# A GRU recurrence: where the biases are added, which state the products read, and where the scan writes

## What was changed

Four edits of the recurrence go together. The biases of r, z and n are added in PSUM by TensorE: six products of the identity with a broadcast column per group of 8 steps, which stand where `gru_unread` products of 256 columns (and one step's HN bias) stood, and six more ahead of the first step; both HN bias products now stand in one step. The sigmoids and the tanh take no bias. The HN products read the finished state h, once, instead of a and b, and so come after the products of a, ahead of those of z. The running operation writes over its own PSUM operand, and the tanh reads its result there.

```diff
@@
+    def gru_add_bias(to, column):
+        nc.tensor.matmul(to, eye, column.to_broadcast([128, 256]), start=False, stop=True, skip_group_check=True)
+
+    def gru_bias(gate, half, group):
+        if gate == 2:
+            gru_add_bias(by_turns(group, half, 1), c("g_bih", 2, 3))
+        else:
+            gru_add_bias(T(group, gate)[:, 256 * half:256 * half + 256], g_bias[:, gate:gate + 1])
+
     def gru_hn_bias(group, half):
-        nc.tensor.matmul(by_turns(group, half, 0), eye, c("g_bhh", 2, 3).to_broadcast([128, 256]), start=False, stop=True, skip_group_check=True)
+        gru_add_bias(by_turns(group, half, 0), c("g_bhh", 2, 3))
@@
                 pe.wait_ge(g_br, n + 1)
                 gru_products(R, 0, g_b[1 - u], False)
-                gru_products(HN, 2, g_b[1 - u], False)
                 pe.wait_ge(g_ar, n + 1)
                 gru_products(R, 0, g_a[1 - u], False).then_inc(g_rp, 1)
-                gru_products(HN, 2, g_a[1 - u], False).then_inc(g_hp, 1)
                 pe.wait_ge(g_hr, n + 1)
+                gru_products(HN, 2, g_hs[1 - u], False).then_inc(g_hp, 1)
                 gru_products(Z, 1, g_hs[1 - u], False).then_inc(g_zp, 1)
@@
                 if done:
                     gru_unread(0, 3, 384)
-                elif st % GS < 5:
-                    gru_unread(1 - group, 3, 256)
-                elif st % GS < 7:
-                    gru_hn_bias(1 - group, st % GS - 5)
+                elif more:
+                    gru_bias(st % GS // 2, st % 2, 1 - group)
+                elif st % GS == 6:
+                    for half in range(2):
+                        gru_hn_bias(1 - group, half)
                 else:
                     gru_add_zeros(1 - group, 0)
         for gate in range(3):
             for half in range(2):
                 gru_x(gate, half, 0, 0)
+                gru_bias(gate, half, 0)
         for half in range(2):
             gru_hn_bias(0, half)
@@
-                nc.scalar.activation(g_0r[u].rearrange("p (n two) -> p n two", two=2)[:, :, 1], T(group, 0)[:, col:col + B], ACT.Sigmoid, bias=g_bias[:, 0:1]).then_inc(g_rr, 1)
+                nc.scalar.activation(g_0r[u].rearrange("p (n two) -> p n two", two=2)[:, :, 1], T(group, 0)[:, col:col + B], ACT.Sigmoid).then_inc(g_rr, 1)
                 act.wait_ge(g_zp, n)
-                nc.scalar.activation(g_z[u][:, :], T(group, 1)[:, col:col + B], ACT.Sigmoid, bias=g_bias[:, 1:2])
-                nc.scalar.activation(g_omz[u][:, :], T(group, 1)[:, col:col + B], ACT.Sigmoid, bias=g_nbz[:, 0:1], scale=-1.0).then_inc(g_zr, 1)
+                nc.scalar.activation(g_z[u][:, :], T(group, 1)[:, col:col + B], ACT.Sigmoid)
+                nc.scalar.activation(g_omz[u][:, :], T(group, 1)[:, col:col + B], ACT.Sigmoid, scale=-1.0).then_inc(g_zr, 1)
                 act.wait_ge(g_t2r, n)
-                nc.scalar.activation(g_n[u][:, :], g_t2[u].rearrange("p (n two) -> p n two", two=2)[:, :, 1], ACT.Tanh, bias=c("g_bih", 2, 3)).then_inc(g_nr, 1)
+                nc.scalar.activation(g_n[u][:, :], by_turns(group, st % GS // 4, 1)[:, B * (st % 4):B * (st % 4) + B], ACT.Tanh).then_inc(g_nr, 1)
@@
-                nc.vector.tensor_tensor_scan(g_t2[u][:, :], g_0r[u][:, :],
-                                             T(group, 2 + st % GS // 4)[:, 2 * B * (st % 4):2 * B * (st % 4) + 2 * B],
-                                             0.0, ALU.mult, ALU.add).then_inc(g_t2r, 1)
+                sums = T(group, 2 + st % GS // 4)[:, 2 * B * (st % 4):2 * B * (st % 4) + 2 * B]
+                nc.vector.tensor_tensor_scan(sums, g_0r[u][:, :], sums, 0.0, ALU.mult, ALU.add).then_inc(g_t2r, 1)
```

More of the change, by code:

```diff
@@ L1495, in build @@
     UN = L
-    g_bias, g_nbz = sb("g_bias", [128, 3]), sb("g_nbz", [128, 1])
-    g_0r, g_t2 = ([sb(f"g_{n}{u}", [128, 2 * B]) for u in range(2)] for n in ("zero_r", "t2"))
+    g_bias = sb("g_bias", [128, 3])
+    g_0r = [sb(f"g_zero_r{u}", [128, 2 * B]) for u in range(2)]
     g_z, g_omz, g_n, g_a, g_b, g_hs = (
@@ L1596, in gru_setup_dve @@
         v.wait_ge(g_setup, 5)
-        nc.vector.tensor_scalar(g_nbz[:, :], g_bias[:, 1:2], -1.0, None, ALU.mult).then_inc(g_hr, 1)
+        nc.vector.memset(spare[:, 9:10], 0.0).then_inc(g_hr, 1)
         nc.vector.tensor_scalar(g_lng2[:, :], c("g_lng"), (1.0 + EPS) ** -0.5, None, ALU.mult).then_inc(r_lng, 1)
```

## The computation

```python
def gru_scan(x, w_ih, w_hh, b_ih, b_hh):
    H = w_hh.shape[1]
    xp = jnp.einsum('bsd,hd->bsh', x, w_ih) + b_ih
    xp = jnp.swapaxes(xp, 0, 1)
    h0 = jnp.zeros((x.shape[0], H), x.dtype)

    def step(h, xt):
        gh = h @ w_hh.T + b_hh
        r = jax.nn.sigmoid(xt[:, :H] + gh[:, :H])
        z = jax.nn.sigmoid(xt[:, H:2 * H] + gh[:, H:2 * H])
        n = jnp.tanh(xt[:, 2 * H:] + r * gh[:, 2 * H:])
        h_new = (1.0 - z) * n + z * h
        return (h_new, h_new)
    _, ys = jax.lax.scan(step, h0, xp)
    return jnp.swapaxes(ys, 0, 1)
...
fwd_out = gru_scan(xn, fwd_w_ih, fwd_w_hh, fwd_b_ih, fwd_b_hh)
rev_out = gru_scan(xn[:, ::-1], rev_w_ih, rev_w_hh, rev_b_ih, rev_b_hh)[:, ::-1]
```

## Baseline

| what | value |
|---|---|
| time, median of 3 runs | 1196.69 us (1196.13 to 1197.01) |
| span of the profiled execution | 1197.4 us |
| TensorE (PE) busy | 1135.9 us (95%) |
| VectorE (DVE) busy | 867.5 us (72%) |
| ScalarE (ACT) busy | 746.6 us (62%) |
| GpSimd (POOL) busy | 623.6 us (52%) |

### One profiled run, no edit

How to read it: one execution, slowest core, us unless ns; L and a number is a source line. 1 busy time by engine, 2 the same in 40 slices (tenths; PEclk the granted TensorE clock), 3 DMA queues, 4 the chain that set the end, 5 groups by cost and what they waited for, 6 DMA issues and landing times.

```text
span 1197.4 us, 43096 instructions
## 1 busy us (share of the span) xinstructions
PE 1135.9 (95%) x16198; PEld 785.2 (66%) x16198; DVE 867.5 (72%) x3148; ACT 746.6 (62%) x2429; POOL 623.6 (52%) x939
## 2 busy tenths in 40 slices
PE   6988989999999989999999998999999999999997
PEld 3346855555555568878888886777777764567665
DVE  5984678999999888888888885555555555765664
ACT  0126869999999845555556555555555556655453
POOL 6012458888888734565655655333333332355545
PEclk9998989999999999999999999999999999899999
DMA  7000000000000000000000000000000000000000
GB/s 243 1 1 1 2 2 2 0 0 0 0 0 0 1 2 3 0 0 0 0 0 0 0 1 2 2 2 2 2 2 2 2 2 1 1 11 19 9 18 19
DMA packets 10863, 10.66 MB, mean 9 GB/s; under 512 B 9232, under 2 KB 9872, under 8 KB 10640
## 3 DMA queue, kind: packets, MB, share of 16 engines
q1 hardware_dynamic: 10768, 9.35, 2.6%
HBM read 7.25 MB, written 2.10 MB: 8 GB/s over the span
## 4 chain that ended last, share of the span: by engine, by line
PE 68%; ACT 20%; DVE 5%; issue 4%; POOL 2%; DMA 0%; SPq 0%; ACTq 0%; POOLq 0%; DVEq 0%
ACT big L789 14%; PE bank L1534 9%; PE bank L1891 5%; PE bank L1909 5%; PE bank L1529 5%; PE bank L1168 5%; PE bank L1517 3%; PE bank L159 3%; PE bank L1157 3%; PE bank L1249 3%; PE bank L1181 3%; PE bank L1198 2%; PE bank L1659 2%; PE bank L1219 2%; PE bank L1239 2%
## 5 line engine op out<-in xcount | busy, mean ns | idle before, releaser
L789 ACT ACTIVATE big<-big 128x128 f32<-128x128 f32 x512 | 213.2, 569 | 2.7 <-DVE big L842 2.7
L789 ACT ACTIVATION_READ_ACCUMULATOR big<-big 128x1 f32 x512 | 172.7, 368 | 0.0
L620 POOL TENSOR_TENSOR big<-big 128x512 f32<-128x512 f32 x128 | 132.8, 1040 | 46.0 <-DVE big L831 44.8
L1627 POOL TENSOR_TENSOR big<-g_a,g_b 64x64 f32<-64x64 f32 x128 | 45.4, 355 | 159.1 <-DVE g_a L1617 159.1
L1071 POOL TENSOR_TENSOR big<-big 128x512 f32<-128x512 f32 x64 | 66.7, 1042 | 115.2 <-DVE big L1366 115.2
L842 DVE CUSTOM_DVE_ANT_0 big<-bank,cst 128x128 f32<-128x128 f32 x512 | 117.9, 286 | 2.9 <-issue 2.8
L1608 DVE TENSOR_TENSOR_SCAN g_t<-g_zero_r,bank 128x128 f32<-128x128 f32 x128 | 53.8, 420 | 83.2 <-ACT g_zero_r L1581 83.2
L738 PEld LDWEIGHTS bank<-cst,big 128*128 128x128 f32 x512 | 56.9, 143 | 63.2 <-POOL big L620 24.0
L1581 ACT ACTIVATE g_zero_r<-bank,g_bias 128x64 f32<-128x64 f32 x128 | 40.8, 319 | 88.4 <-PE bank L1534 88.4
L1952 ACT ACTIVATE big<-bank 128x512 f32<-128x512 f32 x128 | 66.0, 603 | 45.3 <-PE bank L1891 45.3
L1821 POOL TENSOR_TENSOR big<-big 128x512 f32<-128x512 f32 x48 | 60.9, 1270 | 63.5 <-DVE big L2028 61.0
(11 more groups left out here) (272 smaller groups left out, 3142.4 us busy)
## 6 DMA issues: line engine op xcount, KB each, us to landing
cst<-consts_dram SPq DMA_DIRECT2D x1, 3364.5 KB, 14.4
out_dram<-h SPq DMA_DIRECT2D x8, 256.0 KB, 2.6
big<-x_dram SPq DMA_DIRECT2D x3, 512.0 KB, 5.8
cst<-consts_dram SPq DMA_DIRECT2D x3, 256.0 KB
big<-x_dram SPq DMA_DIRECT2D x1, 513.0 KB, 4.2
big<-consts_dram SPq DMA_DIRECT2D x4, 96.0 KB, 2.2
cst<-consts_dram SPq DMA_DIRECT2D x4, 48.0 KB, 2.0
g_ih_exchanged<-consts_dram SPq DMA_DIRECT2D x2, 96.0 KB, 7.4
```

What stands on the lines that cost most here:

```text
L620: nc.gpsimd.tensor_tensor(P, P, a_rs[t % 4].unsqueeze(2).to_broadcast([128, 4, 128]), ALU.mult).then_inc(a_n_r, 1)
L789: m = nc.scalar.activation(P, P, ACT.Exp, bias=a_mx[tb % 4][:, k:k + 1], scale=-1.0, accum_out=a_sm[tb % 4][:, k:k + 1])
```

## Timing with the edit

Run time went down by 1.4%.

The kernel after takes 1180.12 us (median of four runs, 1179.55 to 1181.23) against 1196.56 us: a ratio of 0.9858, 95% interval 0.9844 to 0.9871, about 16.4 us faster.

The account below looks back on a forecast made before the run. The prediction took the recurrence to be bound by one step's latency, 1.92 us; a gain of about 4.7 us less 2.6 at the start gave some 2.1 us, so 1194.6 us, range 1189.5 to 1199.0.

Parts of the forecast that it names:

- The step that failed: On the recurrence's chain, only the tanh gets shorter, reading PSUM instead of SBUF: about 31 to 40 ns a step.
- four links: One recurrence step: products to sigmoid 0.38 us, to running operation 0.42, to tanh 0.45, through VectorE back to TensorE 0.67.
- 2.6 us ahead of the first step: Before the recurrence's first step: six new bias products on the path add 2.6 us, as two took 0.87 us.
- The two terms of the sum: Over the recurrence: about 4.7 us gained by the tanh, less 2.6 us for bias products ahead of the first step.
- The forecast of 31 to 40 ns for the source: Tanh of each step: reading PSUM instead of SBUF gains 31 to 40 ns, over 128 steps 4.0 to 5.1 us.
- the sum: Whole recurrence: a gain of about 4.7 us less 2.6, some 2.1 us.
- The way to a slower kernel: Running operation writing PSUM takes, say, 50 ns more a step: 6.4 us on top, kernel about 1201 us; slower 0.17.
- HN from h would still be in time: In each step, HN waits for h and z comes at most 0.16 us later; both still arrive before they are needed.
- taking HN of a and of b away shortens nothing: On TensorE in each step: the sigmoid of r does not wait for these products, so removing them gains nothing directly.
- the bias products inside the loop cost nothing: On TensorE inside the loop: bias products replace unread ones of the same size and cost nothing more.

## Review

### Why the prediction was wrong

The prediction had the kernel faster, 1194.6 us with a range of 1189.5 to 1199.0. The direction held; the kernel took 1180.1 us, a gain of 16.4 us where 2.1 were forecast.

**The main cause, which the prediction did not see: an activation of ScalarE that reads its bias from a column in SBUF is some 90 ns longer than one without.** Two such activations, the sigmoid of r and the tanh, lie one behind the other on the chain of each of the 128 steps (products of a, sigmoid of r, running operation, tanh, product a of the next state). Given a column of zeros again, with nothing else of the change undone, the sigmoid went from 229 to 318 ns, the tanh from 223 to 313, the mean step from 1.771 to 1.897 us, and the kernel from 1180.1 to 1194.7 us, where the kernel before took 1196.8 on the same chip. With only the biases moved to TensorE, and the other two parts undone, the kernel took 1181.9 us, and 13.3 of the 17.5 us by which the recurrence became shorter were there.

**The step that failed** is the one that named what gets shorter on the chain: the tanh alone, by 31 to 40 ns, for its source in PSUM instead of SBUF. It had read the chain itself rightly, 1.92 us in four links (through three engines, though, not four). But it took the biases' move for a matter of TensorE alone, priced at 2.6 us ahead of the first step and at nothing inside the loop, and gave its other end, the activation that no longer carries a bias, no term. That term is 90 ns twice a step: for a chain that sets every step, about 0.18 us of 1.92.

**The two terms of the sum came out near their sizes.** The tanh in four forms, from four kernels:

| tanh of 128 x 64 | from SBUF | from PSUM |
|---|---|---|
| with a bias column | 350 ns (before) | 313 ns (zeros put back) |
| without | 258 ns (only the biases moved) | 223 ns (after) |

Its source is worth 35 to 37 ns, the column 90 to 92, and the two add. The forecast of 31 to 40 ns for the source was thus right, though the rows it came from gave 31 and the sum, with 4.7 us, took 37. The way to a slower kernel, a running operation that takes 50 ns more a step, did not come about: writing to PSUM it took 429 ns against 421. The sum put nothing for these 8 ns. The start grew by the 2.6 us forecast.

The kernel with the zero column has everything that the prediction counted and lacks only the shorter activations, which it did not count. Its steps take 1.89 us against 1.92, 29 ns less, as 37 for the source less 8 for the running operation would have it; with the longer start its recurrence is 1.3 us shorter than before, where the sum said 2.1. That its whole time, 1194.7 us, lies within 0.1 us of the forecast is luck: the stages that no edit touches differ by more.

**That HN from h would still be in time** held nearly everywhere: of the 80.8 us that VectorE sat idle ahead of the running operations, a wait for TensorE ended 1.9. But the prediction's view that taking HN of a and of b away shortens nothing was true only of the long chain. Once the chain was short, HN from h was worth 2.2 us of the recurrence, by the difference between the kernel with only the biases moved and the one that lacks only the running operation in PSUM.

**Why not the whole 0.21 us a step.** Steps without x products or HN bias products went from 1.92 to 1.71 us, near the sum of what the two activations save (90 and 127 ns) less the 8 of the running operation. Those with x products alternate between about 1.72 and 1.83, as TensorE now holds them: its passes for one step, 0.64 us of recurrent products, 0.64 of x products and 0.44 of a bias product, make 1.72, and in every second step it waits for h besides. The prediction held that the bias products inside the loop cost nothing, as they stand where unread products of the same size stood. On a chain as long as before that is so: with the column of zeros put back, and all bias products in place, all steps but two take 1.89 us, those with x products and those without. But once the chain was short they were in the way. Without them the kernel took 1174.4 us, about 6 us less, and the recurrence 4.3 us less.

The Trainium skill states the price: "ScalarE: Activation LUTs", section "What ACT_TABLE_LOAD costs", says that each [128,1] pointer operand of an activation adds about 93 ns to one with immediates. The traces here agree, with 89 to 92 ns.

The trace of before held the price as well, in ScalarE's groups of other stages:

```profile
L1300 ACT ACTIVATE big<-big 128x512 f32<-128x512 f32 x64 | 40.4, 632 | 37.6 <-DVE big L1355 37.6
...
L1866 ACT ACTIVATE fB<-fB 128x8 f32<-128x8 f32 x16 | 2.6, 223 | 0.0
```

Both are activations from SBUF to SBUF with one name behind the arrow, and the kernel gives them no bias: 632 ns for 512 elements a partition and 223 for 8. A straight line between them, an estimate, gives 268 ns for 64 elements, where the tanh with its column took 350. That is 82 ns for the column, enough for a term.

### What to carry to other kernels

In a chain of small dependent operations, read the names behind the arrow of each activation: a second name is an operand column, and here it cost 90 ns on 64 elements that took 223 without it. Where TensorE has room ahead of the activation, let it add the bias in PSUM, and price a moved operand at both ends, where it goes and where it comes from. Then look again for what holds the step: the shorter chain made work of TensorE that had been free the next limit.

### What the runs showed of the hardware

The cost of a bias column did not depend on where the activation's source lay (92 ns from SBUF, 90 from PSUM), and a column of zeros cost as much as one of values (318 ns against 319 for the sigmoid of r). A running operation over 128 elements that writes over its own operand in PSUM took 429 ns against 421 into SBUF.

TensorE's granted clock fell once inside a recurrence. In the profiled run of the kernel without bias products in the loop, TensorE was busy for 0.92 of 2.00 us just after the sigmoids' table load, and then the granted clock fell:

```profile
748.50:750.50 2.00, 0.92 (x17) 0.73 (x17) 1.11 (x4) 0.91 (x5) 0.48 (x2) 1.00 0.00 0
...
751.00:752.00 1.00, 1.00 (x11) 0.78 (x12) 0.64 (x3) 0.22 (x1) 0.36 (x2) 0.50 0.00 0
752.00:753.00 1.00, 1.00 (x16) 0.88 (x13) 0.40 (x1) 0.53 (x3) 0.31 (x1) 0.50 0.00 0
753.00:754.00 1.00, 1.00 (x8) 0.78 (x9) 0.70 (x4) 0.26 (x2) 0.35 (x1) 0.50 0.00 0
754.00:755.00 1.00, 1.00 (x20) 0.92 (x18) 0.31 (x1) 0.57 (x3) 0.32 (x1) 0.98 0.09 16
```

These are busy times by stretch; behind the stretch and its length come PE, PEld, DVE, ACT and POOL, then the granted clock. For about 3 us it was 0.50, the lower level of 1.2 GHz, and the two steps in it took 2.05 and 2.09 us instead of 1.71. In the kernel after, with the bias products in place, the clock was 1.00 through the same part, though TensorE was busy for only 0.84 of the 2.00 us from 749 to 751 there. So it is not shown that the missing products made the clock fall. The profiled run was also the slowest of its four, 1176.4 us against 1173.8 to 1174.9 of the others.
